# A graph layer with residual and layer norm: the beginning reordered, tail rows and degrees spread over steps 1 to 5, the last node block inside step 20, b2 of the last group added by GpSimd

### What does this kernel compute?

```python
x_i = x[tgt]
x_j = x[src]
feat = jnp.concatenate([x_i, x_j - x_i], axis=-1)      # 25000 x 512
h = jax.nn.relu(feat @ W1 + b1)                        # W1 512 x 512
msg = h @ W2 + b2                                      # W2 512 x 256
out = jax.ops.segment_sum(msg, tgt, num_segments=num_nodes)
deg = jax.ops.segment_sum(jnp.ones((msg.shape[0], 1)), tgt, num_segments=num_nodes)
return out / (deg + 1e-08)
...
x = _layernorm(x + gnn(x, ...))                        # mean and variance over 256 features
```

### What does the change do?

On the load queue only the first node block is loaded ahead of W1, the second follows once W1 has landed, the third and fourth once W2 has; the tail comes after them. ScalarE and VectorE split the weights before they turn to group 0 and the first blocks. Step -1 has no blocks any more, steps 0 and 1 have seven and six, and steps 2 to 19 the remaining 81. In step 0 TensorE begins with layer 1 of group 0, and transposes group 1 and the degrees after its first quarter; GpSimd issues the gathers of steps 0 and 1 in the first two quarters. The degrees are finished in step 1, the tail's statistics, root, scale and rows go to steps 2 and 3, and its store to step 5. The last node block is normalised in the first quarter of step 20 instead of ahead of it. For the last group GpSimd adds b2 to the gathered rows, and ScalarE's `add_bias` leaves that group out. Of the scattered rows 174 instead of 168 are dealt to steps 20 to 46. Below is the diff, cut to its core.

```diff
@@ -41,14 +41,16 @@
 ACT_ROWS = 3
...
 HOLD = FILL_STEPS + 3
-ROWS_WITH_GATHERS = 168
+ROWS_WITH_GATHERS = 174
 AHEAD = 3
-FIRST_BLOCKS = 7
+EARLY_BLOCKS = (3, 10, 16)
...
-    return FIRST_BLOCKS + (BLOCKS - FIRST_BLOCKS) * u // FILL_STEPS
+    if u < 2:
+        return EARLY_BLOCKS[u]
+    return EARLY_BLOCKS[2] + (BLOCKS - EARLY_BLOCKS[2]) * (u - 2) // (FILL_STEPS - 2)
...
@@ -226,7 +222,7 @@
             if phase != "fill":
...
             if u < 0:
-                return [(b, b % SLOTS, b // SLOTS) for b in range(AHEAD, FIRST_BLOCKS)]
+                return []
             return [(b, b % SLOTS, b // SLOTS) for b in range(blocks_before(u), blocks_before(u + 1))]
...
@@ -280,12 +276,16 @@
             sp.dma_start(dst_int[0:1, 1:EROW + 2], dst[0:EROW + 1].rearrange("(q e) -> q e", q=1)).then_inc(dst_in, 16)
...
                          dst[FULL * EROW - 1:EDGES].rearrange("(q e) -> q e", q=1)).then_inc(dst_in, 16)
-            for b in range(SLOTS - 1):
-                load_block((b, b, 0))
-            sp.dma_start(tail, x[BLOCKS * BLOCK:NODES, :].rearrange("(p r) f -> p r f", p=TAIL)).then_inc(tail_in, 16)
+            load_block((0, 0, 0))
+            sp.wait_ge(w1_in, 16)
+            load_block((1, 1, 0))
             sp.wait_ge(same_ready, 1)
             sp.dma_start(same_dram.rearrange("(q e) -> q e", e=EROW), same_bf[:, :]).then_inc(same_out, 16)
+            sp.wait_ge(w2_in, 16)
+            for b in range(2, SLOTS - 1):
+                load_block((b, b, 0))
             sp.dma_start(b2_row[:, :], b2.partition_broadcast(P)).then_inc(b2_wide, 16)
+            sp.dma_start(tail, x[BLOCKS * BLOCK:NODES, :].rearrange("(p r) f -> p r f", p=TAIL)).then_inc(tail_in, 16)
             for blk in ahead_blocks():
...
@@ -378,13 +377,16 @@
                 gathers = live(u + 2) and not (u < 0)
...
                 rows = row_parts(u, phase)
-                if phase == "fill" and live(u):
+                if u < FILL_STEPS and live(u) or u == LAST:
                     add_b2(u)
...
                 for c in range(HC):
-                    if gathers:
+                    if gathers and u > 1:
                         gather(u + 2, par, c)
+                    elif gathers and c < 2:
+                        gather(u + 2, par, 2 * c)
+                        gather(u + 2, par, 2 * c + 1)
                     if phase == "fill":
...
@@ -488,19 +495,16 @@
             nc.scalar.activation(w1_hi[:, 2:4], w1_raw[:, 2:4], ACT.Copy).then_inc(w_hi, 1)
...
             nc.scalar.activation(w1_hi[:, 0:2], w1_raw[:, 0:2], ACT.Copy).then_inc(w_hi, 1)
+            act.wait_ge(w2_in, 16)
+            nc.scalar.activation(w2_hi[:, :, :], w2_raw, ACT.Copy).then_inc(w_hi, 1)
             split_x(0, 0, 0)
             split_x(0, 0, 1)
-            act.wait_ge(w2_in, 16)
-            nc.scalar.activation(w2_hi[:, :, :], w2_raw, ACT.Copy).then_inc(w_hi, 1)
             root((0, 0, 0))
             normalise_rows((0, 0, 0))
-            root((1, 1, 0))
             split_x(0, 0, 2)
             split_x(0, 0, 3)
+            root((1, 1, 0))
             normalise_rows((1, 1, 0))
-            act.wait_ge(tail_var, 1)
-            nc.scalar.activation(t_std[:, :], t_stats[:, :, 2], ACT.Sqrt, bias=eps[0:TAIL, :], scale=1.0 / FEAT)\
-                .then_inc(tail_root, 1)
             act.wait_ge(b1_in, 16)
...
@@ -508,28 +512,34 @@
                 blocks = parts(step_blocks(u, phase))
...
                 for c in range(HC):
-                    if c == 2 and live(u - 1) and u - 1 >= FILL_STEPS:
+                    if c == 2 and FILL_STEPS <= u - 1 < LAST:
                         add_bias(u - 1, 1 - par)
...
                         root(before(blk))
+                    if u == FILL_STEPS and c == 0:
+                        root(LAST_BLOCK)
                     if c == 1 and live(u - 2):
...
                         normalise_rows(before(blk))
+                    if u == FILL_STEPS and c == 0:
+                        normalise_rows(LAST_BLOCK)
                     for blk in blocks[c][1:]:
...
                             final_row(s, t)
-            fill_steps(step, after_zero=normalise_tail)
-            root(LAST_BLOCK)
-            normalise_rows(LAST_BLOCK)
+                if u == 2:
+                    root_tail()
+                if u == 3:
+                    normalise_tail()
+            fill_steps(step)
             scatter_steps(step)
...
@@ -585,6 +595,8 @@
...
                 pe.wait_ge(h_lo_done, HC * s + c + 1)
+                if c == 0 and s == 1:
+                    pe.wait_ge(cols_ready, 4)
                 if c == 0:
...
                 for m in range(MC):
@@ -615,15 +627,15 @@
                 if u == 0:
...
                     pe.wait_ge(cols_ready, 3)
-                if u == 1:
-                    pe.wait_ge(cols_ready, 4)
                 for c in range(HC):
+                    if u == 0 and c != 1:
+                        layer1(u, par, c)
                     if live(u + 1) and c % 2 == 0:
...
                         turn_x(u + 1, 1 - par, c + 1)
-                    if u < 0 and c == 1:
+                    if u == 0 and c == 1:
                         turn_table(3, deg_row)
-                    if live(u):
+                    if live(u) and (u > 0 or c == 1):
                         layer1(u, par, c)
...
@@ -714,37 +726,41 @@
             chained(nc.vector.tensor_copy(ends_same[:, :], l1[0:1, 0, 0:EROWS]))
...
                                          ALU.mult, ALU.add).then_inc(carry_ready, 1)
-            columns(2, put[:, :, :]).then_inc(cols_ready, 1)
             dve.wait_ge(w_hi, 1)
...
                 .then_inc(w_lo, 1)
+            dve.wait_ge(w_hi, 2)
+            nc.vector.tensor_tensor(w1_lo[:, 0:2], w1_raw[:, 0:2], w1_hi[:, 0:2].bitcast(F32), ALU.subtract)\
+                .then_inc(w_lo, 1)
+            columns(2, put[:, :, :]).then_inc(cols_ready, 1)
+            dve.wait_ge(w_hi, 3)
+            nc.vector.tensor_tensor(w2_lo[:, :, :], w2_raw, w2_hi[:, :, :].bitcast(F32), ALU.subtract).then_inc(w_lo, 1)
+            block_stats((0, 0, 0))
+            split_x(0, 0, 0)
+            split_x(0, 0, 1)
+            block_scale((0, 0, 0))
+            block_stats((1, 1, 0))
+            split_x(0, 0, 2)
+            split_x(0, 0, 3)
             dve.wait_ge(carry_turned, 1)
...
                                          ALU.mult, ALU.add).then_inc(rows_ready, 1)
-            block_stats((0, 0, 0))
-            dve.wait_ge(w_hi, 2)
-            nc.vector.tensor_tensor(w1_lo[:, 0:2], w1_raw[:, 0:2], w1_hi[:, 0:2].bitcast(F32), ALU.subtract)\
-                .then_inc(w_lo, 1)
-            split_x(0, 0, 0)
-            split_x(0, 0, 1)
-            dve.wait_ge(w_hi, 3)
-            nc.vector.tensor_tensor(w2_lo[:, :, :], w2_raw, w2_hi[:, :, :].bitcast(F32), ALU.subtract).then_inc(w_lo, 1)
-            block_scale((0, 0, 0))
-            block_stats((1, 1, 0))
-            split_x(0, 0, 2)
-            split_x(0, 0, 3)
             block_scale((1, 1, 0))
             block_stats((2, 2, 0))
-            dve.wait_ge(tail_in, 16)
-            for n in range(0, NODE_ROWS, 2):
-                last = pair_stats(t_stats[:, n:n + 2], tail[:, n:n + 2])
-            last.then_inc(tail_var, 1)
-            dve.wait_ge(tail_root, 1)
-            nc.vector.reciprocal(t_rstd[:, :], t_std[:, :]).then_inc(tail_chain, 1)
-            dve.wait_ge(tail_chain, 1)
-            nc.vector.scalar_tensor_tensor(out=t_shift[:, :], in0=t_stats[:, :, 1], scalar=-1.0, in1=t_rstd[:, :],
-                                           op0=ALU.mult, op1=ALU.mult).then_inc(tail_ready, 1)
+            def tail_statistics():
+                dve.wait_ge(tail_in, 16)
+                for n in range(0, NODE_ROWS, 2):
+                    last = pair_stats(t_stats[:, n:n + 2], tail[:, n:n + 2])
+                last.then_inc(tail_var, 1)
+            def tail_scale():
+                dve.wait_ge(tail_root, 1)
+                nc.vector.reciprocal(t_rstd[:, :], t_std[:, :]).then_inc(tail_chain, 1)
+                dve.wait_ge(tail_chain, 1)
+                nc.vector.scalar_tensor_tensor(out=t_shift[:, :], in0=t_stats[:, :, 1], scalar=-1.0, in1=t_rstd[:, :],
+                                               op0=ALU.mult, op1=ALU.mult).then_inc(tail_ready, 1)
...
@@ -769,12 +785,12 @@
             def last_sums(half):
                 if half == 0:
+                    dve.wait_ge(l2_done, HC * LAST + HC)
                     dve.wait_ge(same_in[0], landed(LAST, 0, 16))
...
                 for m in range(MC):
-                    dve.wait_ge(biased, MC * (LAST - FILL_STEPS) + m + 1)
                     dve.wait_ge(summed, MC * (LAST - 1 + half) + m + 1)
...
                         sums[:, m, cut], same[:, 0, cut], l2[:, 0, m, cut], sums[:, m, before_cut:before_cut + 1],
@@ -785,6 +801,8 @@
                 dve.wait_ge(turned_back, 2 * s + half + 1)
...
                     dve.wait_ge(residual, s + 1)
```

(34 more changed lines are left out.)

### Where does the old version spend its time?

How to read it: one execution, slowest core, us unless ns; L and a number is a source line. 1 busy time by engine, 2 the same in 40 slices (tenths; PEclk the granted TensorE clock), 3 DMA queues, 4 the chain that set the end, 5 groups by cost and what they waited for, 6 DMA issues and landing times.

```text
span 998.6 us, 14109 instructions
## 1 busy us (share of the span) xinstructions
PE 942.3 (94%) x4715; PEld 791.9 (79%) x4715; DVE 689.5 (69%) x1310; ACT 660.7 (66%) x1293; POOL 681.7 (68%) x711
## 2 busy tenths in 40 slices
PE   2599999999999999999999999999999999999990
PEld 1478888888888888878888888888888888888880
DVE  5669989989989999865555565565555655555562
ACT  3777787787777777756656656556656655665662
POOL 6657666666666666667777777777777777777653
PEclk9799999999999999999999999999999999999995
DMA  7999989989989989832222323332333333333221
GB/s 234 307 317 299 322 284 334 312 303 318 325 292 320 317 293 318 293 104 69 78 80 86 92 89 91 97 93 94 98 100 97 95 102 95 99 105 100 83 71 47
DMA packets 65828, 181.03 MB, mean 181 GB/s; under 512 B 14517, under 2 KB 22346, under 8 KB 65756
## 3 DMA queue, kind: packets, MB, share of 16 engines
q1 hardware_dynamic: 35560, 109.12, 30.8%
q0 software_dynamic: 28224, 69.34, 23.4%
q10 hardware_dynamic: 1972, 1.68, 0.6%
HBM read 110.91 MB, written 76.94 MB: 188 GB/s over the span
## 4 chain that ended last, share of the span: by engine, by line
PE 90%; DVE 3%; DMA 2%; ACT 2%; issue 1%; POOL 0%; POOLq 0%; ACTq 0%; DVEq 0%
PE l L578 17%; PE l L582 17%; PE l L580 17%; PE l L594 9%; PE l L592 9%; PE l L593 8%; PE turn L568 8%; PE l L610 4%; DMA hold<-in_L_gnn_W_dram 1%; ACT node L438 1%; DVE n_stats L682 1%; DMA node<-in_x_dram 1%; DVE hold L793 0%; DVE xt_lo L701 0%; DMA out_dram<-node 0%
## 5 line engine op out<-in xcount | busy, mean ns | idle before, releaser
L578 PE MATMUL l<-xt_hi,w_hi 128*128 128x512 f32 (+1 forms) x784 | 315.1, 402 | 0.0
L582 PE MATMUL l<-xt_hi,w_lo 128*128 128x512 f32 (+1 forms) x784 | 306.6, 391 | 0.0
L580 PE MATMUL l<-xt_lo,w_hi 128*128 128x512 f32 (+1 forms) x784 | 306.1, 390 | 0.0
L457 ACT ACTIVATE h_hi<-l,b_col 128x512 fp32r<-128x512 f32 x196 | 134.2, 685 | 225.4 <-PE l L582 224.7
L751 DVE TENSOR_TENSOR h_lo<-l,h_hi 128x512 fp32r<-128x512 f32 x196 | 135.3, 690 | 189.6 <-ACT l L458 189.6
L357 POOL DMA_INDIRECT out_dram<-hold,put x196 | 198.3, 1012 | 93.9 <-issue 48.0
L350 POOL DMA_INDIRECT hold<-in_x_dram,take x196 | 191.6, 978 | 57.8 <-issue 49.5
L350 POOL DMA_INDIRECT xj<-in_x_dram,take x196 | 190.9, 974 | 53.6 <-issue 50.9
L438 ACT ACTIVATE node<-node,n_shift,n_rstd 128x256 f32<-128x256 f32 x294 | 155.1, 594 | 46.7 <-DVE n_shift L696 46.7
L701 DVE TENSOR_TENSOR xt_lo<-turn,xt_hi 128x512 fp32r<-128x512 f32 x196 | 133.4, 682 | 57.8 <-ACT xt_hi L452 57.5
L582 PEld LDWEIGHTS l<-xt_hi,w_lo 128*128 128x128 f32 x784 | 148.1, 189 | 31.2
(11 more groups left out here) (76 smaller groups left out, 875.2 us busy)
## 6 DMA issues: line engine op xcount, KB each, us to landing
node<-in_x_dram SPq DMA_DIRECT2D x97, 512.0 KB, 6.2
out_dram<-node SPq DMA_DIRECT2D x97, 512.0 KB, 5.0
same<-same_dram SPq DMA_DIRECT2D x49, 128.0 KB, 3.4
hold<-in_x_dram,take POOLq DMA_INDIRECT x196, 3.0
xj<-in_x_dram,take POOLq DMA_INDIRECT x196, 3.6
out_dram<-hold,put POOLq DMA_INDIRECT x196, 2.4
hold<-in_L_gnn_W_dram ACTq DMA_DIRECT2D x1, 1024.0 KB, 11.7
hold<-in_L_gnn_W_dram ACTq DMA_DIRECT2D x1, 512.0 KB, 16.5
```

What stands on the lines that cost most here:

```text
L457: nc.scalar.activation(h_hi[:, c], l1[:, c % 2], ACT.Relu, bias=b1_col[:, c:c + 1])
L578: nc.tensor.matmul(l1[:, c % 2, cut], w1_hi[:, k, cols], xt_hi[:, par, k, cut], start=(k == 0), stop=False)
L580: nc.tensor.matmul(l1[:, c % 2, cut], w1_hi[:, k, cols], xt_lo[:, par, k, cut], start=False, stop=False)
L582: last = nc.tensor.matmul(l1[:, c % 2, cut], w1_lo[:, k, cols], xt_hi[:, par, k, cut], start=False, stop=(k == KC - 1))
```

### How fast was the old version?

| what | value |
| --- | --- |
| median of three runs | 1001.33 us (999.68 to 1002.09) |
| profiled execution, its own time | 1000.45 us |
| its span | 998.6 us |
| TensorE busy | 942.3 us, 94% of the span |
| VectorE busy | 689.5 us, 69% |
| GpSimd busy | 681.7 us, 68% |
| ScalarE busy | 660.7 us, 66% |
| moved by DMA | 181.03 MB |

### Faster or slower?

| kernel | median | runs |
| --- | --- | --- |
| before | 1001.61 us | 20 (999.68 to 1002.53) |
| changed | 1003.62 us | 20 (1002.50 to 1005.57) |

What follows compares the result with a forecast made beforehand. The prediction took TensorE to bound the kernel, with time to win only where it idles or runs at half clock: 6.5 + 1.5 + 2.8 = 10.8 us, so 990.5 us, between 985.5 and 996.5.

Steps and rivals of the forecast that it cites:

- the beginning: Start of the kernel up to step 1's layer 1: 6.5 us won after 3 us are taken off.
- the change of phase: Step 20: moving the last block's normalisation inside the step shortens TensorE's 1.67 us wait, saving about 1.5 us.
- the end: Last group: GpSimd adds b2 early, so VectorE's last sums need not wait for ScalarE's bias; 2.8 us saved.
- The weights W1 some 3 us earlier: Start of the kernel: with one block of x queued ahead, W1 arrives about 3 us sooner than 14.33 us.
- Layer 1 of step 1 near 49 us: TensorE in step 1: layer 1 starts near 49 us instead of 58.76, 9 to 10 us earlier.
- 3 us given back: Steps 0 and 1 with seven and six blocks, plus the tail's statistics, may push TensorE: 3 us taken off.
- The degrees leave the path: Start of the kernel: the degrees no longer hold up step 1's layer 1; no size of its own.
- The rival that was written down: Steps 0 and 1: seven and six blocks starve TensorE to half clock, losing about 15 us, about 1005 us; slower 0.03.

Runs made afterwards that it cites:

- the tail mended: The changed kernel with ScalarE's tail root and tail rows moved half a step later, VectorE's tail work left in place: 998.59 us, ratio 0.9966 to the kernel before.

### Why was the prediction wrong?

The prediction was 990.5 us, 10.8 us faster, as 6.5 us from the beginning, 1.5 from the change of phase and 2.8 from the end. Measured were 1003.62 us, 2.0 us slower.

The main cause of the slower kernel is that the tail's work ties ScalarE to VectorE at the ends of steps 2 and 3. ScalarE stands 4.62 us for the tail's statistics and 3.68 us for its shift, while the first split of the next group (the high part of its transposed rows, which TensorE needs) waits behind them in its stream, and the two steps that follow last 21.62 and 23.46 us instead of 19.02. With the same work placed half a step later on ScalarE alone, ScalarE's waits are gone and the kernel takes 998.59 us, 0.34% faster than before; with only the tail's spread put into the kernel before, it takes 1006.44 us, 0.63% slower. The Trainium skill says on its page "PSUM — Partial Sum Buffer", section "Engine vs sequencer instructions", that the queues of ScalarE, VectorE and GpSimd are strict FIFO; the trace agrees, as the transposes of group 4 were done at 98.69 us and ScalarE, held by the tail's root, began their split at 103.69; in the kernel before it began at 98.46.

The second cause is the seven and six node blocks in steps 0 and 1. With five and four instead, the tail being mended, the kernel takes 994.17 us, another 4.4 us less. Fewer blocks alone, with the tail as the change has it, was not run, so it is not shown that only the tail could turn the sign.

Step by step:

- The weights W1 some 3 us earlier: their first conversion came 5.6 us earlier. But the first layer-1 product moved by 0.2 us, because group 0's rows landed 2.0 us later than before and ScalarE still took block 0's root and rows ahead of the second half of group 0. W1 was not the wait that ended last.
- Layer 1 of step 1 near 49 us, 9 to 10 us earlier: it began at 52.58, 6.2 us earlier, so this term was over a third short. The gain came from where it was expected: TensorE's waits of 6.21, 2.39 and 2.23 us behind the blocks of step -1 and the degrees became 1.07 and 3.06.
- 3 us given back: this term failed. It named more blocks in steps 0 and 1 and the tail's statistics, but no working stood behind its size, and the tail was in it as work that pushes TensorE, not as a wait of ScalarE for VectorE. TensorE's lead over the kernel before, taken at the transposes of each group of edges, fell from 5.5 us at group 2 (step 1) to -7.1 at group 6 (step 5), 12.6 us given back. The first 5.5 us are put down to the seven and six blocks: with the tail mended, the lead fell by 8.1 us from group 2 to group 3, with five and four blocks by 0.4. The other 7.0 us are the tail, 5.75 of them its wait, as they fell away with the same work half a step later. The tail's work on ScalarE and VectorE is 4 us in all; what it cost depended on where in the streams it stood.
- The degrees leave the path: TensorE's wait of 2.23 us for them at 57.87 us is gone. With their arithmetic moved on to the end of step 1, in the kernel with the tail mended, the time was 999.58 us against 998.59, so they were not what the lead was lost to.
- Change of phase, about 1.5 us: TensorE's wait there fell from 1.67 to 0.65 us, and step 20 gave 1.0 us.
- End, 2.8 us: VectorE's last sums follow its scale at once. From the last group's transposes to the end of the span it took 49.9 us instead of 53.1, 3.2 us less.

So 6.2 + 1.0 + 3.2 = 10.4 us were won where the terms came to 9.5 + 1.5 + 2.8 = 13.8, and 13.3 us were lost after layer 1 of step 1 had begun, where 3 had been allowed.

The rival that was written down, blocks that starve TensorE in steps 0 and 1 at a cost of about 15 us, did act, and TensorE fell to the half clock there (granted clock 0.66 between 50 and 60 us). But it was worth about 5.5 us; that its 1005 us lie so near the measured 1003.62 is chance, as 7.0 us came from the tail. The wait of one engine on another was not seen: it needed the order of the two streams at the boundary of a step, and not busy shares. The kernel before showed one such wait, ScalarE standing 2.90 us at 426.80 us for VectorE's shift of the last block and TensorE paying 1.67 us; the change shortened that one and put two like it at the ends of steps 2 and 3.

### What carries over to other kernels?

In a pipeline over engines with fixed streams, look at side work by its wait and not only by its duration: an instruction that waits for another engine's last work of a step, placed as the first work of the next step, takes away the lead that the engine had. Here 4 us of work cost 7.0 us in that place and 1.3 half a step later. Put the consumer half a step behind its producer, and look in the old trace for a tie of the same kind, which gives an idea of the price. And work that is spread out must fit the steps that take it: seven and six blocks stalled TensorE in steps 0 and 1; with five and four it reached group 3 11.9 us sooner, but only 4.4 us of that were left at the end, as the other four blocks went to steps that TensorE already filled.

### What did the runs show of the hardware?

Beside GpSimd's addition of b2 in step 0 VectorE was held up. In the changed kernel:

```profile
28.48 3.34 DVE L747 TENSOR_TENSOR_SCAN hold<-hold,carry 98x256 f32<-98x256 f32 x1
...
28.88 2.38 POOL L364 TENSOR_TENSOR hold<-hold,b_row 128x1024 f32<-128x1024 f32 x1
...
31.74 0.15 DVE L706 RECIPROCAL n_rstd<-n_std 128x4 f32<-128x4 f32 x1
```

The scan over 98 partitions and 256 elements, which took 0.75 us in the kernel before, took 3.34 us and ended 0.56 us after the addition beside it. The changed kernel and all its five variants have the addition at this place, and in each of them an instruction of VectorE with two operands in SBUF ends just behind it: in four the scan (2.92 to 3.34 us long, ending 0.56 or 0.57 us after the addition), in two the second block's shift of four elements, which took 2.42 and 2.50 us instead of 0.16 and ended 0.03 us after. One of these two has the changed kernel's instructions up to there; its scan had merely started 0.41 us sooner. The Trainium skill says on its page "SBUF — State Buffer", section "Who interferes with whom", that a VectorE instruction with two SBUF inputs contends with a GpSimd instruction that reads SBUF, that the port pair they share is an exclusive lock, and that issue order decides who blocks. The trace agrees that one blocks outright. By the records VectorE's instruction starts 0.01 to 0.40 us ahead of the addition in five of the six and is still the one that waits, so the start in a record does not tell who holds the port. What it cost the kernel is open, as VectorE met it in all six.

After its long stalls in the changed kernel TensorE ran at half the clock: products of 512 columns started 0.43 us apart instead of 0.23 for 10, 8 and 8 products after the stalls of 3.06, 3.35 and 2.57 us that ended at 51.81, 67.04 and 131.55 us. The granted clock was 0.66 between 50 and 60 us, 0.88 between 60 and 70 and 0.83 between 130 and 140, mixes of the levels of 1.2 and 2.4 GHz. That adds about 2.0, 1.6 and 1.6 us to the stalls. So the stall at 67.04 with its 1.6 us is most of the 5.5 us that group 3 came late, 24.48 us after group 2 instead of 19.02, and the tail's 7.0 us hold the 1.6 us behind the stall at 131.55.
